# Attention in runs of eight score and eight value units, with four score slots turning over all eight PSUM banks

## The chip, the core and the metric

The kernel runs on one core of one Trainium2 chip. The metric is the device time of one launch in microseconds (us), less is better. The engines named below are TensorE (PE, with its weight loads shown apart as PEld), VectorE (DVE), ScalarE (ACT), GpSimd (POOL) and SyncE (SP), which issues the DMAs.

## What is computed

Gated cross-attention (16 heads of width 64, 2 batches, 1024 queries, 2048 keys) and then a gated int8 layer. Cut to its core:

```python
lat = layer_norm(latents); ctx = layer_norm(context)
q = heads(lat @ Wq);  k, v = heads(split(ctx @ Wkv));  k = apply_rope(k, cos, sin)
attn = jnp.clip(jnp.einsum('bhnd,bhsd->bhns', q, k) * scale, -11.0, 11.0)
attn = softmax(attn, axis=-1)
x = x + tanh(g_xattn) * (heads_back(jnp.einsum('bhns,bhsd->bhnd', attn, v)) @ Wo + bo)
x = x + tanh(g_ffn) * int8_matmul(_layernorm(x), rhs)
```

## The kernel before

Three stages run one after the other: `projections` (Q, K and V, written to scratch in HBM), `attention`, and `output` (the matmul with Wo, layer norm, quantising and the int8 layer).

`attention` loops over 16 pairs of heads (2 batches, 8 pairs each); `pair(n, slot)` is written once for each engine, with pairs 2 to 13 in a loop on the chip and pairs 0, 1, 14 and 15 written out. A pair is 32 units: two halves of 512 queries, and in each half 16 steps of 128 keys. One unit is two heads' scores of 128 keys by 512 queries. Each engine works through its own list in order, and semaphores tie the lists together:

- PE, `scores`: six matmuls for each unit (three terms, two heads side by side on the array's upper and lower 64 rows) into one score slot of two PSUM banks. There are three slots (`BANKS`), so unit u waits until ACT has read unit u - 3 (semaphore `exped`).
- ACT, `exps`: the exponential of a unit, from the slot into `prob` in SBUF.
- DVE, `clip` and `add_probs`: for each batch of four units one clip over 4096 columns, and the additions that build the softmax's denominators in `prob_sum` (two for each batch, one for the first batch of a half).
- PE, `values`: two matmuls for each unit, which the trace shows as four records (two heads side by side on the array's columns), added up over the 16 steps of a half in the bank `value_ps`. `sums` then sums `prob_sum` over the partitions into the bank `sum_ps`.
- ACT copies `value_ps` to `o_raw` and `sum_ps` to `sum_row`. SP stores the sums to HBM and loads them back spread over the partitions; DVE joins their two parts and takes the reciprocal (`reciprocals`); SP sends that through HBM again to broadcast it; DVE multiplies (`normalise`); SP stores the result.

PE's list alternates: the scores of batch b (four units), then the values of batch b - 1, eight times in a pair, with `sums` twice. DVE's `prob` has two buffers, one batch each. SP's list for a pair (`after`) holds the stores and loads just named, and between the reciprocals of half 0 and the sums of half 1 the load of K, Q and V for the pair after next (ten DMAs, 4 MB). The last pair's end is done in `output`, where POOL does the `normalise`.

Of the kernel before, what the change touches and what calls it, by code (L numbers as in the profile page):

```python
# [12 lines left out]
P = 128  # L13
# [26 lines left out]
def flamingo_kernel(  # L40
# [22 lines left out]
    sum_scr = nc.dram_tensor("sum_scr", (ALLPAIRS, 2, 4, CH), F32, kind="Internal").ap()  # L63
# [10 lines left out]
    with ExitStack() as ctx:  # L74
# [45 lines left out]
        late = Late(sb, sem, o_raw, o_out)  # L120
# [15 lines left out]
class Late:  # L136

    def __init__(self, sb, sem, o_raw, o_out):
        self.o_in = sb("o_in", [P, 2, OT, P])
        self.o_hi = sb("o_hi", [P, 2, OT, P], F32R)  # L140
        self.wo_hi = sb("wo_hi", [P, OT, DIM], F32R)
# [4 lines left out]
        self.o_raw = o_raw  # L146
        self.o_out = o_out
        self.recip = sb("recip", [P, NQ])
        self.sum_row = sb("sum_row", [P, CH])
        self.sum_sq = sb("sum_sq", [P, 2, 4, CH // P])  # L150
        self.sum_both = sb("sum_both", [P, 2, 2, CH // P])
# [7 lines left out]
        self.sum_joined = sem("sum_joined")  # L159
# [3 lines left out]
        self.o_copied = sem("o_copied")  # L163
        self.o_made = sem("o_made")
        self.o_stored = [sem(f"o_stored{i}") for i in range(2)]

class PairEnds:
# [4 lines left out]
    def store_sums(self, sp, n, half):  # L172
        late = self.late
        sp.wait_ge(late.sum_copied, 2 * n + half + 1)
        sp.dma_start(self.sum_scr[n, half], late.sum_row[0:P:SUM_ROWS, :]).then_inc(late.sum_stored, 16)

    def load_sums(self, sp, n, half):
        late = self.late
        sp.wait_ge(late.sum_stored, 16 * (2 * n + half + 1))
        sp.dma_start(late.sum_sq[:, half, :, :], self.sum_scr[n, half].rearrange("g (p j) -> p g j", p=P)  # L180
                     ).then_inc(late.sum_in[half], 16)
# [21 lines left out]
    def reciprocals(self, dve, n, half):  # L203
        late = self.late
        turn = 2 * n + half
# [6 lines left out]
        dve.reciprocal(late.rec_sq[:, half, :, :], late.sum_both[:, half, :, :]).then_inc(late.rec_made, 1)  # L212

    def normalise(self, eng, n, half):
# [3 lines left out]
        eng.wait_ge(late.o_copied, 2 * n + half + 1)  # L218
# [780 lines left out]
def attention(nc, ctx, load_pair, k_st, q_st, v_st, kqv_in, v_stored, late, ends, gate_tanh, bo, ready,  # L999
# [3 lines left out]
    BATCH_UNITS = 4  # L1003
    UNITS = 2 * STEPS
    BATCHES = UNITS // BATCH_UNITS
    HALF_BATCHES = BATCHES // 2
    BANKS = 3
    ADDS = 2 * HALF_BATCHES - 1
# [3 lines left out]
    prob = sb("prob", [P, 2, BATCH_UNITS, 2 * CH])  # L1012
# [15 lines left out]
    def first(n, k=1):  # L1028

        return isinstance(n, int) and n < k  # L1030

# [13 lines left out]
    def _(sp):  # L1045
        def load(n, slot, b, pair):

            quad, j = sp.snap(pair // 2), sp.snap((pair % 2) * 2)
            if not first(n, 2):
                sp.wait_ge(valued, BATCHES * (n - 1))  # L1050
# [17 lines left out]
        def load_prepared():  # L1068
# [4 lines left out]
            for part, tile in ((0, late.wo_hi), (1, late.wo_lo)):  # L1073
                sp.dma_start(tile[:, :, :].bitcast(F32), ready.wo_scr[part].rearrange("(t p) n -> p t n", p=P)
                             ).then_inc(late.prepared_in, 16)
# [17 lines left out]
        after(n, (BATCH - 1, PAIRS - 2), (BATCH - 1, PAIRS - 3))  # L1093
        for half in range(2):
# [9 lines left out]
    def _(pe):  # L1104
        def scores(n, slot, b):
            if b == 0:
                pe.wait_ge(kqv_in[slot], KQV * (n // 2 + 1))
            for u in range(b * BATCH_UNITS, (b + 1) * BATCH_UNITS):
                half, s = divmod(u, STEPS)
                cols = slice(half * CH, (half + 1) * CH)  # L1110
                if u >= BANKS:
                    pe.wait_ge(exped, UNITS * n + u - BANKS + 1)
                elif not first(n):
                    pe.wait_ge(exped, UNITS * n - (UNITS - 1 - u) % BANKS)
                for t, (k_part, q_part) in enumerate(TERMS):
                    for a in range(2):
                        rows = slice(a * DHEAD, (a + 1) * DHEAD)
                        last = pe.matmul(score_ps[:, u % BANKS, a, :], k_st[slot][rows, k_part, s * P:(s + 1) * P],  # L1118
# [3 lines left out]
        def values(n, slot, b):  # L1122
            pe.wait_ge(clipped, BATCHES * n + b + 1)
            if b % HALF_BATCHES == 0 and not (first(n) and b == 0):
                pe.wait_ge(late.o_copied, 2 * n + b // HALF_BATCHES)
            for i in range(BATCH_UNITS):
                s = (b * BATCH_UNITS + i) % STEPS
                for a in range(2):
                    rows = slice(a * DHEAD, (a + 1) * DHEAD)
                    last = pe.matmul(value_ps[rows, :], v_st[slot][:, s, rows], prob[:, b % 2, i, a * CH:(a + 1) * CH],  # L1130
                                     start=(s == 0), stop=(s == STEPS - 1))
            last.then_inc(valued, 1)

        def sums(n, half):

            pe.wait_ge(added, ADDS * (2 * n + half + 1))
            if not (first(n) and half == 0):
                pe.wait_ge(late.sum_copied, 2 * n + half)
            for j in range(2):
                for a in range(2):  # L1140
                    row = (2 * j + a) * SUM_ROWS
                    last = pe.matmul(sum_ps[row:row + SUM_ROWS, :], ones[:, 0:SUM_ROWS], prob_sum[:, half, j, a, :],  # L1142
                                     start=True, stop=True)
            last.then_inc(summed, 1)

        def pair(n, slot):
            for b in range(BATCHES):
                scores(n, slot, b)
                if b >= 1:
                    values(n, slot, b - 1)  # L1150
                elif not first(n):
                    values(n - 1, 1 - slot, BATCHES - 1)
                if b == 1 and not first(n):
                    sums(n - 1, 1)
                if b == HALF_BATCHES + 1:
# [3 lines left out]
        values(ALLPAIRS - 1, 1, BATCHES - 1)  # L1159
# [3 lines left out]
    def _(act):  # L1163
        def exps(n, b):
            for u in range(b * BATCH_UNITS, (b + 1) * BATCH_UNITS):
                if u % BATCH_UNITS == 0 and not (first(n) and b < 2):

                    act.wait_ge(valued, BATCHES * n + b - 1)
                    act.wait_ge(added, ADDS * (2 * n + (b - 2) // HALF_BATCHES) + 2 * ((b - 2) % HALF_BATCHES) + 1)
                act.wait_ge(scored, UNITS * n + u + 1)  # L1170
                act.activation(prob[:, b % 2, u % BATCH_UNITS, :], score_ps[:, u % BANKS, :, :], ACT.Exp, scale=SCALE  # L1171
                               ).then_inc(exped, 1)

        def copy_values(n, half):
            act.wait_ge(valued, BATCHES * n + HALF_BATCHES * (half + 1))
            if not first(n):
                act.wait_ge(late.o_made, 2 * n + half - 1)
            act.activation(late.o_raw[:, half * CH:(half + 1) * CH], value_ps[:, :], ACT.Copy).then_inc(late.o_copied, 1)

        def copy_sums(n, half):  # L1180
# [3 lines left out]
            act.activation(late.sum_row[:, :], sum_ps[:, :], ACT.Copy).then_inc(late.sum_copied, 1)  # L1184

        def pair(n, slot):
            for b in range(BATCHES):
                if b == 1 and not first(n):
                    copy_values(n - 1, 1)
                if b == HALF_BATCHES + 1:  # L1190
                    copy_values(n, 0)
                if b == 2 and not first(n):
                    copy_sums(n - 1, 1)
                if b == HALF_BATCHES + 2:
                    copy_sums(n, 0)
                exps(n, b)
                if isinstance(n, int) and n == ALLPAIRS - 2 and b == 6:
# [7 lines left out]
        copy_values(ALLPAIRS - 1, 1)  # L1205
# [3 lines left out]
    def _(dve):  # L1209
        def clip(n, b):  # L1210
            tile = prob[:, b % 2, :, :]
            dve.wait_ge(exped, UNITS * n + (b + 1) * BATCH_UNITS)
# [363 lines left out]
```

## Time and profile before

| | |
|---|---|
| median of 3 runs | 1465.24 us (1463.15 to 1466.81) |
| span of the profiled execution | 1465.0 us |
| that execution's own time | no number is given apart from its span |
| attention, first score matmul to last sums | 465.5 to 1344.9 us |
| one pair of heads inside the loop | 54.5 to 54.6 us |
| PE, DVE, ACT busy over the span | 98%, 87%, 48% |

The span is the time from the first to the last instruction of the profiled execution. A busy share says only that the engine had an instruction in it: PE's matmuls overlap each other in the trace, so 98% is not a measure of how well the array is used. The span's sections are read by their windows, since `attention` alone is 879 of 1465 us.

### The profile page before, as it was taken

Reading aid. Unit: us, or ns where it says so; the run is one execution under the profiler, and the core shown is the slowest. Engines: PE = TensorE matmul, PEld = TensorE weight load, DVE = VectorE, ACT = ScalarE, POOL = GpSimd, SP = SyncE. Lnnn points to the kernel's source line nnn. Section 1 sums busy time; section 2 is a strip of 40 time slices with the busy share of each in tenths; the row PEclk is TensorE's granted clock in tenths of the full one; section 3 lists DMA queues with packets and bytes.
Section 4 is the critical chain, followed back from the end, with each engine's and each line's share of the span. In section 5 each row is a group of like instructions: output and inputs, shape, how many; then the busy total and the mean of one; then the engine's idle time right before and its main releaser. Section 6 shows DMA issues by size and latency. Waiting matters only on the chain. (4 is left out here: it accounts for less than half of the span.)

```text
span 1465.0 us, 22445 instructions
## 1 busy us (share of the span) xinstructions
PE 1440.9 (98%) x7938; PEld 871.0 (59%) x7938; DVE 1267.7 (87%) x1112; ACT 704.3 (48%) x821; POOL 101.8 (7%) x66
## 2 busy tenths in 40 slices
PE   8999999999999999999999999999999999999997
PEld 7887888888887444444444444444444444444774
DVE  6757878878765999999999999999999999996997
ACT  4432222222133565565565655655656656654342
POOL 0400000000000000000000000000000000001775
PEclk9999999999999999999999999999999999999998
DMA  8788777766867255451451452452452352403552
GB/s 279 276 273 263 249 253 242 243 219 234 269 189 238 68 130 181 124 130 40 121 129 44 115 129 48 111 129 52 107 129 58 101 130 58 103 16 91 159 168 87
DMA packets 156991, 219.22 MB, mean 150 GB/s; under 512 B 39696, under 2 KB 89872, under 8 KB 149776
## 3 DMA queue, kind: packets, MB, share of 16 engines
q1 hardware_dynamic: 152816, 212.55, 49.9%
q10 hardware_dynamic: 4128, 6.04, 1.1%
q8 instruction: 29, 0.48, 0.1%
q14 instruction: 18, 0.15, 0.0%
HBM read 133.70 MB, written 84.84 MB: 149 GB/s over the span
## 5 line engine op out<-in xcount | busy, mean ns | idle before, releaser
L1171 ACT ACTIVATE prob<-score_ps 128x1024 f32<-128x1024 f32 x512 | 483.2, 1032 | 199.1 <-PE score_ps L1118 199.1
L1130 PE MATMUL value_ps<-prob,v_st 128*64 128x512 f32 x2048 | 467.7, 598 | 1.2 <-DVE prob L1213 1.2
L1229 DVE TENSOR_TENSOR prob_sum<-prob_sum,prob 128x2048 f32<-128x2048 f32 x192 | 440.1, 2292 | 13.5
L1118 PE MATMUL score_ps<-q_st,k_st 64*128 64x512 f32 x3072 | 395.1, 403 | 2.1 <-PEq L112 2.1
L1118 PEld LDWEIGHTS score_ps<-q_st,k_st 64*128 64x128 f32 x3072 | 272.9, 185 | 172.6 <-issue 105.6
L1213 DVE TENSOR_SCALAR prob<-prob 128x4096 f32<-128x4096 f32 x128 | 292.6, 2286 | 42.2 <-ACT prob L1171 40.0
L1130 PEld LDWEIGHTS value_ps<-prob,v_st 128*64 128x64 f32 x2048 | 135.6, 136 | 267.9 <-issue 265.4
L886 DVE TENSOR_TENSOR k_cos<-k_raw,rope 128x1024 f32<-128x1024 f32 x32 | 39.2, 1224 | 57.2 <-ACT k_raw L716 57.2
L1538 POOL MEMSET unround<- 128x1 f32 x1 | 0.1, 98 | 1271.1 <-POOLq L122 1271.1
L716 ACT ACTIVATE k_raw<-proj_ps 128x1024 f32<-128x1024 f32 x31 | 31.9, 1028 | 107.9 <-PE proj_ps L245 107.0
L725 ACT ACTIVATE v_out<-proj_ps 128x1024 f32<-128x1024 f32 x31 | 31.9, 1029 | 105.6 <-PE proj_ps L245 105.6
L1225 DVE TENSOR_TENSOR prob_sum<-prob 128x2048 f32<-128x2048 f32 x32 | 73.4, 2292 | 1.8
L245 PE MATMUL proj_ps<-tok_hi,wkv_hi 128*128 128x512 f32 x248 | 66.5, 390 | 2.8 <-DVE q_lo L853 2.8
L245 PE MATMUL proj_ps<-tok_lo,wkv_hi 128*128 128x512 f32 x248 | 67.1, 393 | 0.0
L245 PE MATMUL proj_ps<-tok_hi,wkv_lo 128*128 128x512 f32 x248 | 67.0, 392 | 0.0
L245 PE MATMUL proj_ps<-wkv_hi,tok_hi 128*128 128x512 f32 x248 | 66.3, 389 | 0.0
L245 PE MATMUL proj_ps<-wkv_hi,tok_lo 128*128 128x512 f32 x248 | 66.3, 389 | 0.0
L245 PE MATMUL proj_ps<-wkv_lo,tok_hi 128*128 128x512 f32 x248 | 66.3, 389 | 0.0
L1184 ACT ACTIVATE sum_row<-sum_ps 128x512 f32<-128x512 f32 x32 | 19.2, 599 | 94.1 <-PE sum_ps L1142 94.1
L245 PEld LDWEIGHTS proj_ps<-tok_hi,wkv_hi 128*128 128x128 f32 x248 | 46.8, 189 | 12.9 <-issue 3.2
L245 PEld LDWEIGHTS proj_ps<-tok_lo,wkv_hi 128*128 128x128 f32 x248 | 47.1, 190 | 9.9
L245 PEld LDWEIGHTS proj_ps<-tok_hi,wkv_lo 128*128 128x128 f32 x248 | 46.8, 189 | 9.7
(125 smaller groups left out, 1312.7 us busy)
## 6 DMA issues: line engine op xcount, KB each, us to landing
k_st<-k_scr SPq DMA_DIRECT2D x128, 256.0 KB, 6.2
k_scr<-k_hi SPq DMA_DIRECT2D x64, 256.0 KB, 2.9
v_scr<-v_out SPq DMA_DIRECT2D x32, 512.0 KB, 3.8
k_scr<-k_lo SPq DMA_DIRECT2D x64, 256.0 KB, 4.6
q_st<-q_scr SPq DMA_DIRECT2D x16, 1024.0 KB, 10.8
v_st<-v_scr SPq DMA_DIRECT2D x16, 1024.0 KB, 13.7
q_scr<-q_hi SPq DMA_DIRECT2D x32, 256.0 KB, 5.3
q_scr<-q_lo SPq DMA_DIRECT2D x32, 256.0 KB, 5.7
```

The lines of the kernel that those rows point to most:

```text
L245: last = pe.matmul(acc, s, m, start=(n == 0), stop=(n == len(terms) - 1))
L716: act.activation(k_raw[:, j % 2, :, :], banks(what, j, order), ACT.Copy).then_inc(k_copied, 1)
L725: act.activation(v_out[:, j, :], banks(what, j, order), ACT.Copy).then_inc(v_copied, 1)
L886: last = dve.tensor_tensor(made[:, :, :], k_raw[:, s, :, :], rope[:, slot, f:f + 1, :].broadcast_to((P, 2, CH)), ALU.mult)
L1118: last = pe.matmul(score_ps[:, u % BANKS, a, :], k_st[slot][rows, k_part, s * P:(s + 1) * P], q_st[slot][rows, q_part, cols], start=(t == ...
L1130: last = pe.matmul(value_ps[rows, :], v_st[slot][:, s, rows], prob[:, b % 2, i, a * CH:(a + 1) * CH], start=(s == 0), stop=(s == STEPS - 1))
L1171: act.activation(prob[:, b % 2, u % BATCH_UNITS, :], score_ps[:, u % BANKS, :, :], ACT.Exp, scale=SCALE).then_inc(exped, 1)
L1184: act.activation(late.sum_row[:, :], sum_ps[:, :], ACT.Copy).then_inc(late.sum_copied, 1)
L1213: dve.tensor_scalar(tile, tile, CLIP_LOW, CLIP_HIGH, ALU.max, ALU.min).then_inc(clipped, 1)
L1225: dve.tensor_tensor(total, halves[0], halves[1], ALU.add).then_inc(added, 1)
L1229: dve.tensor_tensor(total, total, halves[j], ALU.add).then_inc(added, 1)
L1538: pool.memset(unround[:, :], -ROUND).then_inc(unround_set, 1)
```

## The change

PE now computes the scores of eight units in one go and then the values of eight units (`RUN`), four times in a pair. `prob` holds two buffers of eight units. The three score slots and the two banks for values and sums become four slots that share all eight PSUM banks: run r starts its units at slot r, and the values of run r - 1 go into the slot that run r reads first and no longer needs (`value_bank`), once ACT has read the fifth unit of the run (`freed`). The sums go into the second bank of such a slot (`sum_bank`).

Since a slot is given back after each run, the values of a half (two runs) are no longer added up in PSUM: ACT copies each run's part, to `o_raw` and `o_rest`, and DVE adds them (`join`; POOL for the last pair). The sums, in turn, are now added up in PSUM over both parts, in 256 columns on four strips of the array, so the joining addition on DVE is gone from `reciprocals`. To make room in SBUF, `wo_hi` lies over `k_st0` and is loaded after pair 14's values instead of early.

DVE still clips and adds in parts of four units (`PART`), with the same tile shapes as before.

```diff
 class PairEnds:
     def reciprocals(self, dve, n, half):
...
-        dve.tensor_tensor(late.sum_both[:, half, :, :], late.sum_sq[:, half, 0:2, :], late.sum_sq[:, half, 2:4, :],
-                          ALU.add).then_inc(late.sum_joined, 1)
-        dve.wait_ge(late.sum_joined, turn + 1)
...
+    def join(self, eng, n, half):
+        late = self.late
+        cols = slice(half * CH, (half + 1) * CH)
+        eng.wait_ge(late.o_copied, 4 * n + 2 * half + 2)
+        eng.tensor_tensor(late.o_raw[:, cols], late.o_raw[:, cols], late.o_rest[:, cols], ALU.add
+                          ).then_inc(late.o_joined, 1)
 def attention(...):
-    BATCH_UNITS = 4
+    RUN = 8
+    SLOTS = 4
+    PART = 4
...
-    score_ps = ps("score_ps", [P, BANKS, 2, CH])
-    value_ps = ps("value_ps", [P, CH])
-    sum_ps = ps("sum_ps", [P, CH])
+    score_ps = ps("score_ps", [P, SLOTS, 2, CH])
+    def value_bank(r):
+        return score_ps[:, (r + 1) % SLOTS, 0, :]
+    def sum_bank(r):
+        return score_ps[:, (r + 1) % SLOTS, 1, 0:SUM_COLS]
...
     def load(n, slot, b, pair):
-                sp.wait_ge(valued, BATCHES * (n - 1))
+                sp.wait_ge(valued, RUNS * (n - 1))
...
     def scores(n, slot, r):
+                bank = (r + i) % SLOTS
+                if i >= SLOTS:
+                    pe.wait_ge(exped, UNITS * n + u - SLOTS + 1)
+                elif i < SLOTS - 1 and not start:
+                    pe.wait_ge(exped, UNITS * n + u - SLOTS + 2)
+                elif i == SLOTS - 1 and not start:
+                    pe.wait_ge(exped, UNITS * n + r * RUN - SLOTS + 1)
+                    if not (first(n) and r == 1):
+                        pe.wait_ge(late.o_copied, RUNS * n + r - 1)
+                        if r % 2:
+                            pe.wait_ge(late.sum_copied, 2 * n + r // 2)
...
     def values(n, slot, r, freed):
+            pe.wait_ge(exped, freed)
+            for i in range(RUN):
+                if i % PART == 0:
+                    pe.wait_ge(clipped, PARTS * n + (r * RUN + i) // PART + 1)
...
     def exps(n, r):
+            if not (first(n) and r < 2):
+                act.wait_ge(valued, RUNS * n + r - 1)
+                act.wait_ge(added, ADDS * (2 * n + (r - 2) // 2) + (ADDS if r % 2 else 2 * RUN_PARTS - 1))
...
     def pair(n, slot):      # vector
+                if b == 0 and not first(n):
+                    ends.join(dve, n - 1, 0)
...
+                if b == 4 and not first(n):
+                    ends.join(dve, n - 1, 1)
 def output(...):            # gpsimd, turn 5
                 for half in range(2):
+                    ends.join(pool, LAST, half)
```

On PE, in pair 1 as it is written out, the list read before (`score_ps<-q_st,k_st` are scores, `value_ps<-prob,v_st` values, the last number counts matmuls):

```order
L1118 MATMUL score_ps<-q_st,k_st 128x512 x24
L1130 MATMUL value_ps<-prob,v_st 64x512 x8
L1118 MATMUL score_ps<-q_st,k_st 128x512 x24
L1130 MATMUL value_ps<-prob,v_st 64x512 x8
L1142 MATMUL sum_ps<-prob_sum,ones 32x512 x4
```

and at the same place it now reads (values and sums, too, are written to `score_ps`):

```order
L1141 MATMUL score_ps<-q_st,k_st 128x512 x48
L1153 MATMUL score_ps<-prob,v_st 64x512 x16
L1164 MATMUL score_ps<-prob_sum,ones 32x256 x8
L1141 MATMUL score_ps<-q_st,k_st 128x512 x48
L1153 MATMUL score_ps<-prob,v_st 64x512 x16
```

Two alternations of 24 score and 8 value matmuls have become one of 48 and 16; the sums are eight matmuls of 256 columns instead of four of 512.

On DVE, at the start of pair 1 (`prob<-prob` is a clip, `prob_sum` the additions, `o_out<-o_raw,recip` the `normalise` of pair 0), the list read before:

```order
L207 TENSOR_TENSOR sum_both<-sum_sq 128x8
L212 RECIPROCAL rec_sq<-sum_both 128x8
L1213 TENSOR_SCALAR prob<-prob 128x4096
L1225 TENSOR_TENSOR prob_sum<-prob 128x2048
L1213 TENSOR_SCALAR prob<-prob 128x4096
L1229 TENSOR_TENSOR prob_sum<-prob_sum,prob 128x2048 x2
L221 TENSOR_TENSOR o_out<-o_raw,recip 128x512
```

and now:

```order
L209 RECIPROCAL rec_sq<-sum_sq 128x8
L1239 TENSOR_SCALAR prob<-prob 128x4096
L1252 TENSOR_TENSOR prob_sum<-prob 128x2048
L215 TENSOR_TENSOR o_raw<-o_raw,o_rest 128x512
L1239 TENSOR_SCALAR prob<-prob 128x4096
L1256 TENSOR_TENSOR prob_sum<-prob_sum,prob 128x2048 x2
L225 TENSOR_TENSOR o_out<-o_raw,recip 128x512
```

Clips and additions are the same in number and shape; in each half a small addition over 8 columns goes and a `join` over 512 columns comes.

## Rows read from the trace of the kernel before

**Rows 1.** Windows: stretch, its us, busy us by engine, then granted PE clock, DMA.
```profile
900.00:1000.00 100.00, 100.00 (x622) 47.40 (x620) 94.43 (x52) 60.06 (x67) 0.00 (x0) 1.00 0.42 103
```

**Rows 2.** Timeline of PE, from 900.3 us: start, us until its end, instructions, count.
```profile
900.58 3.04 PE L1118 MATMUL score_ps<-q_st,k_st 64*128 64x512 f32 x24
903.56 3.65 PE L1130 MATMUL value_ps<-prob,v_st 128*64 128x512 f32 x16
907.14 3.06 PE L1118 MATMUL score_ps<-q_st,k_st 64*128 64x512 f32 x24
...
913.71 1.06 PE L1142 MATMUL sum_ps<-prob_sum,ones 128*32 128x512 f32 x8
914.71 3.05 PE L1118 MATMUL score_ps<-q_st,k_st 64*128 64x512 f32 x24
```

**Rows 3.** Timeline of PE's weight loads in the same stretch; in brackets idle time before.
```profile
900.58 1.91 PEld L1118 LDWEIGHTS score_ps<-q_st,k_st 64*128 64x128 f32 x18 [0.81 <-issue]
902.66 0.53 PEld L1118 LDWEIGHTS score_ps<-q_st,k_st 64*128 64x128 f32 x6 [0.18 <-ACT prob L1171]
...
904.04 0.14 PEld L1130 LDWEIGHTS value_ps<-prob,v_st 128*64 128x64 f32 x2 [0.28 <-issue]
904.47 0.14 PEld L1130 LDWEIGHTS value_ps<-prob,v_st 128*64 128x64 f32 x2 [0.29 <-issue]
```

**Rows 4.** Timeline of ACT in the same stretch.
```profile
901.58 3.77 ACT L1171 ACTIVATE prob<-score_ps 128x1024 f32<-128x1024 f32 x4 [2.80 <-PE score_ps L1118]
```

**Rows 5.** Lines by form, 465 to 1346 us: busy us, mean ns, idle before.
```profile
L1171 ACT ACTIVATE prob<-score_ps 128x1024 f32<-128x1024 f32 x512 | 483.2, 1032 | 199.1 <-PE score_ps L1118 199.1
```

**Rows 6.** Timeline of DVE, from the end of a pair over half of the next.
```profile
906.35 0.20 DVE L212 RECIPROCAL rec_sq<-sum_both 128x8 f32<-128x8 f32 x1
...
933.42 0.16 DVE L207 TENSOR_TENSOR sum_both<-sum_sq 128x8 f32<-128x8 f32 x1
933.62 0.20 DVE L212 RECIPROCAL rec_sq<-sum_both 128x8 f32<-128x8 f32 x1
933.74 2.28 DVE L1213 TENSOR_SCALAR prob<-prob 128x4096 f32<-128x4096 f32 x1
...
939.22 2.29 DVE L1213 TENSOR_SCALAR prob<-prob 128x4096 f32<-128x4096 f32 x1 [0.88 <-ACT prob L1171]
...
946.19 0.68 DVE L221 TENSOR_TENSOR o_out<-o_raw,recip 128x512 f32<-128x512 f32 x1
946.79 2.29 DVE L1213 TENSOR_SCALAR prob<-prob 128x4096 f32<-128x4096 f32 x1
...
953.74 2.28 DVE L1213 TENSOR_SCALAR prob<-prob 128x4096 f32<-128x4096 f32 x1
...
966.51 2.29 DVE L1213 TENSOR_SCALAR prob<-prob 128x4096 f32<-128x4096 f32 x1 [0.90 <-ACT prob L1171]
```

**Rows 7.** Timeline of SP's DMA issues around a pair's start.
```profile
910.33 4.06 SPq L103 DMA_DIRECT2D k_st<-k_scr  x8
...
929.13 0.39 SPq L180 DMA_DIRECT2D sum_sq<-sum_scr  x1
```

**Rows 8.** DMA issues: count, KB each, median us from issue to landing.
```profile
sum_sq<-sum_scr SPq DMA_DIRECT2D x32, 8.0 KB, 1.9
```

**Rows 9.** Timeline of DVE, its first clip and last additions in attention.
```profile
471.17 2.29 DVE L1213 TENSOR_SCALAR prob<-prob 128x4096 f32<-128x4096 f32 x1 [11.75 <-ACT prob L1171]
...
1339.11 4.62 DVE L1229 TENSOR_TENSOR prob_sum<-prob_sum,prob 128x2048 f32<-128x2048 f32 x2
```

**Rows 10.** Timeline of the output stage around POOL's last `normalise`.
```profile
1379.97 2.55 POOL L221 TENSOR_TENSOR o_out<-o_raw,recip 128x512 f32<-128x512 f32 x2
...
1386.20 0.75 DVE L1454 SCALAR_TENSOR_TENSOR x_mid<-wo_ps,gate_tanh,x_bias 128x512 f32<-128x512 f32 x1 [0.89 <-POOL x_bias L1526]
...
1392.32 0.72 ACT L1432 ACTIVATE y_int<-y_clip,unround 128x512 bf16<-128x512 f32 x1 [3.10 <-DVE y_clip L1493]
...
1394.86 0.40 PE L1390 MATMUL turn_ps<-ident_bf,y_int 128*128 128x128 bf16 x4
```

More of the change, by code:

```diff
@@ L163, in __init__ @@
         self.o_copied = sem("o_copied")
+        self.o_joined = sem("o_joined")
         self.o_made = sem("o_made")
@@ L1093, in _ @@
         after(n, (BATCH - 1, PAIRS - 2), (BATCH - 1, PAIRS - 3))
+        sp.wait_ge(valued, RUNS * (n + 1))
+        sp.dma_start(late.wo_hi.bitcast(F32), ready.wo_scr[0].rearrange("(t p) n -> p t n", p=P)
+                     ).then_inc(late.prepared_in, 16)
         for half in range(2):
@@ L1104, in _, with scores @@
     def _(pe):
-        def scores(n, slot, b):
-            if b == 0:
+        def scores(n, slot, r):
+            if r == 0:
                 pe.wait_ge(kqv_in[slot], KQV * (n // 2 + 1))
-            for u in range(b * BATCH_UNITS, (b + 1) * BATCH_UNITS):
+            start = first(n) and r == 0
+            for i in range(RUN):
+                u = r * RUN + i
                 half, s = divmod(u, STEPS)
                 cols = slice(half * CH, (half + 1) * CH)
[L1111 to L1114, printed above, removed]
+                bank = (r + i) % SLOTS
[9 more added lines that the diff above has]
+                            pe.wait_ge(late.sum_copied, 2 * n + r // 2)
                 for t, (k_part, q_part) in enumerate(TERMS):
@@ L1117, in scores, with values @@
                         rows = slice(a * DHEAD, (a + 1) * DHEAD)
-                        last = pe.matmul(score_ps[:, u % BANKS, a, :], k_st[slot][rows, k_part, s * P:(s + 1) * P],
+                        last = pe.matmul(score_ps[:, bank, a, :], k_st[slot][rows, k_part, s * P:(s + 1) * P],
                                          q_st[slot][rows, q_part, cols], start=(t == 0), stop=(t == len(TERMS) - 1))
                 last.then_inc(scored, 1)
[L1122 to L1127, printed above, removed]
+        def values(n, slot, r, freed):
+            pe.wait_ge(exped, freed)
+            for i in range(RUN):
+                if i % PART == 0:
+                    pe.wait_ge(clipped, PARTS * n + (r * RUN + i) // PART + 1)
+                s = (r * RUN + i) % STEPS
                 for a in range(2):
                     rows = slice(a * DHEAD, (a + 1) * DHEAD)
-                    last = pe.matmul(value_ps[rows, :], v_st[slot][:, s, rows], prob[:, b % 2, i, a * CH:(a + 1) * CH],
-                                     start=(s == 0), stop=(s == STEPS - 1))
+                    last = pe.matmul(value_bank(r)[rows, :], v_st[slot][:, s, rows],
+                                     prob[:, r % 2, i, a * CH:(a + 1) * CH], start=(i == 0), stop=(i == RUN - 1))
             last.then_inc(valued, 1)
@@ L1231, in pair @@
         def pair(n, slot):
-            for b in range(BATCHES):
+            for b in range(PARTS):
                 clip(n, b)
@@ L1535, in turn @@
                 for half in range(2):
+                    ends.join(pool, LAST, half)
+                for half in range(2):
                     ends.normalise(pool, LAST, half)
```

121 lines of the change are left out of this document (61 added, 60 removed).

## The prediction

> **What bounds the kernel now.** I read the windows first, since attention is a stage of its own. In 100 us of it PE is busy for 100.00 us, DVE for 94.43, ACT for 60.06, at a granted clock of 1.00 [rows 1]. So PE is the bound there and DVE stands close behind. Next I read PE's timeline, to see what a period is made of [rows 2]. The scores of four units start at 900.58 and the values follow at 903.56, 2.98 us later; the next scores start at 907.14, after 3.58 us of values. A period is 6.56 us; with sums in it (913.71 to 914.71) it is 1.00 longer. Eight periods and two sums make a pair: 8 x 6.56 + 2.0 = 54.5 us, as measured.
>
> How much of a period is streaming, and how much is the turn from one kind of matmul to the other? The weight loads give the pitch [rows 3]. Two value records lie side by side, and the next two start 0.43 us later (904.04, 904.47), so 16 records need 8 x 0.43 = 3.43 of their 3.58 us: 0.15 for the turn. For scores, nine side-by-side loads begin within 1.91 - 0.18 us; leaving out the first, which is loaded ahead by about 0.1, they come every 0.23 us, so 12 need 2.76 of 2.98: 0.22 for the turn. One alternation thus costs 0.37 us, and a pair has eight.
>
> Then I read DVE's timeline, since DVE is what PE would run into [rows 6]. Half a pair, from the clip at 939.22 to that at 966.51, takes 27.29 us, of which DVE stood idle only once, 0.90 us waiting for ACT's exponentials. An instruction that does not wait starts 0.08 before its predecessor's shown end (946.19 + 0.68 against 946.79), so that wait may have cost 0.98. Without it half a pair is 26.3 to 26.4, a pair **52.6 to 52.8 us**, against PE's 54.5. DVE has less than 2 us to spare.
>
> The Trainium skill, Perfetto Trace Analysis, section Identifying the Most-Contended Engine, says that occupancy is a fair measure for VectorE but matmul busy time is none for TensorE. By its first half, 94.43% leaves DVE 3.0 us in a pair of 54.5, and DVE's floor would be 51.5. The trace leaves DVE less. A clip of 2.29 us and two additions of 4.62, less the 0.08, make 6.83, but from clip to clip it takes 6.95 (946.79 to 953.74) [rows 6, 9]: in each of eight batches DVE idles 0.12 us with its own work in hand. The sum goes by the timeline; the other floor is the last rival.
>
> **The change, part by part.**
>
> *PE.* Four alternations in a pair instead of eight. By the turns alone a run of eight would take 2 x 6.56 - 0.37 = 12.75 us. But eight units need four slots twice, so ACT has a say. The first exponential starts 1.00 us after the first score matmul (901.58 against 900.58); they follow each other every (3.77 - 1.03)/3 = 0.91 us and last 1.03 [rows 2, 4, 5]. Unit 7 needs the slot of unit 3, read at 1.00 + 3 x 0.91 + 1.03 = 4.76; PE itself gets there at about 0.1 + 7 x 0.69 = 4.9: no wait worth counting. The values need the fifth exponential, done at 1.00 + 4 x 0.91 + 1.03 = 5.67, and a load follows its release by 0.05 (901.58 + 1.03 against 902.66) [rows 3]: 5.72. PE's own work gives 2 x 2.98 - 0.22 = 5.74. Both ends meet, so scores take 5.74 and values 2 x 3.58 - 0.15 = 7.01: **12.75 us a run**. If turning cost nothing and the 0.37 belonged to something that stays, a run would take 13.12. I take the first, since the pitches are seen directly.
>
> Sums: each strip of the array still streams 512 columns of both parts, 2 x 256 instead of 1 x 512, so I keep 1.00 us each [rows 2]. A pair on PE: 4 x 12.75 + 2 x 1.0 = **53.0 us**.
>
> *DVE.* `sum_both` goes: 933.42 to 933.62, 0.20 us, twice a pair. A `join` comes twice; it is an addition of the shape and place of `normalise`, which takes 0.60 (946.19 to 946.79) [rows 6]. Clips and additions stay. A pair on DVE: 52.6 to 52.8 - 0.4 + 1.2 = **53.4 to 53.6 us**. This is above PE's 53.0, so DVE becomes the bound, and some 0.5 us of PE's gain in each pair is lost to it.
>
> *Does DVE really run without a wait?* `prob` now holds two runs. When DVE finishes run r - 2, ACT may begin run r at once and needs 3 x 0.91 + 1.03 = 3.8 us for four units, while DVE still has run r - 1 to do, two clips and three or four additions, 11.5 us at least (6.95 from one clip with two additions to the next, 946.79 to 953.74, and 2.3 less for the first of a half). DVE should work without a break from its first clip.
>
> *ACT* copies four value parts in a pair instead of two; it idled 199.1 us before exponentials [rows 5], and the copies fall into the 1.00 us before a run's first one. The slot they free is that of unit 3, wanted 2 us into the run. Free of cost.
>
> *SP's queue.* The K, Q and V load waits for `valued`, which now comes 6.2 us later after a pair's start (12.75 against 6.56). Behind it in the queue stand the sums of half 1, and DVE's second reciprocal waits for these. Before: reciprocal of half 0 at 906.35, loads at 910.33, the sums' reload issued at 929.13, landed about 1.9 later at 931.0 [rows 6 to 8], 24.7 us after that reciprocal; DVE took its second one at 933.62. After the change DVE starts pair 0 about 1.0 + 3.8 = 4.8 us behind PE; PE lacks an earlier pair's values and sums there (8.0 us), DVE only 2.5 (below), so it starts pair 1 some 4.8 + 51.0 - 45.0 = 10.8 us behind. The loads wait for the reciprocal's trip (10.8 + 4.0), then, not for `valued` at 12.75, and the same 24.7 us holds against half a pair of DVE's work, 26.3 + 0.6 - 0.2 = 26.7 us. The slack is 2 us; with none left each us would cost DVE a us a pair.
>
> *`wo_hi`* is loaded within pair 15, whose 50 us cover it: nothing.
>
> *The output stage.* POOL gets two joins at turn 5 beside the two `normalise`, which take 2.55 us there [rows 10], so another 2.55. x_mid waited for POOL already (0.89 us at 1386.20), so the chain behind shifts: y_int at 1392.32 would end at 1392.32 + 0.72 + 2.55 = 1395.6, and PE's transposes wanted it at 1394.86. PE waits 0.7 us; I count 0.8, bounds 0 and 2.55.
>
> **The sum.** DVE's first clip is at 471.17 and its last addition ends at 1339.11 + 4.62 = 1343.73 [rows 9]; PE's sums follow as before. After: 16 x 53.4 to 53.6, less 2.5 for pair 0, which has no earlier pair's two joins, two `normalise` and reciprocal, less 0.1 for pair 15: 851.8 to 855.0, so it ends at 1323.0 to 1326.2. That saves 17.5 to 20.7, less 0.8: 16.7 to 19.9. The profiled span is 1465.0, the median 1465.24, so both give 1445 to 1448.5; I say **1447 us**.
>
> **The rivals.**
>
> *PE stays the bound (12 in 100).* A run takes more than 12.75, because the scores wait for slots or the turn is cheaper than the pitches say. From 12.9 on (4 x 12.9 + 2.0 = 53.6) PE sets the pace; at 13.0 a pair is 54.0, 0.5 less than now: 8 us gained, 1457. The pitch of the scores speaks against it, ACT's timing leaves little room for it.
>
> *It does not do what it says (8 in 100).* The 0.37 belongs to each four units, not to the turn: run 13.12, pair 54.5, POOL's 0.8 on top: 1466. Within 0.3% of before.
>
> *The sums come back too late (6 in 100).* The reload behind 4 MB of K, Q and V lands later than 26.7 us after the first reciprocal. DVE then stalls in some 13 pairs. The whole turns slower once 13 such stalls exceed the 18 us gained, at a slip of 2.0 + 1.4 = 3.4 us; at 5 us it is 13 x 3.0 - 18 = 21 slower, 1486. Against it: from issue to reload was 18.8 us, and DVE's lag cannot shrink while DVE is the bound.
>
> *The clock falls (3 in 100).* PE now waits for DVE in each pair, some 0.5 us. If the granted clock fell from its upper level, 2.4 GHz, to 1.2 in 5 us of each pair, PE would lose 2.5 us, a pair would take 55.5, the whole 1482. Rows speak against it: the clock stood at 1.00 throughout [rows 1]. The Trainium skill, TensorE: Matmul & The Clock Gate, section A second HAM failure mode: psum-queue depth-cycling, describes such a loss where PE goes around PSUM's banks and idles briefly between groups. No row here shows it.
>
> *DVE's short gaps close (3 in 100).* With a floor of 94.43% of 54.5 = 51.5 [rows 1], DVE after is at 51.5 - 0.4 + 1.2 = 52.3, PE's 53.0 sets the pace, and 16 x 1.5 = 24 us less 0.8 are saved: 1442. This is what the occupancy rule above gives; the gaps come back in every batch, though.
>
> **How the numbers follow.** My forecast gets 68 in 100. The range, 1442 to 1458, takes in the floor's bounds, POOL's, the last rival, and a PE-bound pair up to 54.0; outside lie about 17 in 100. A measurement of this kernel tells about 0.3% (4.4 us) from no change. Faster: 68 + 3 + 12 = 83; same: 8; slower: 6 + 3 = 9.
>
> **What would show it.** In the profile after, a pair takes 53.4 to 53.6 us between the same clips in the second half of attention; DVE's wait for ACT (0.9 each half) is gone; PE instead waits for DVE at the sums or the values; score runs take 5.7 and value runs 7.0; attention's last addition ends near 1325. Wrong would be a pair of 54 or more with PE without a wait, or DVE idle before its reciprocals.

## The result and the profile after

The changed kernel takes 1443.3 us (median of 4 runs, 1442.2 to 1444.0) against 1465.6 us for the kernel before on the same chip (4 runs, 1463.2 to 1466.8): a ratio of 0.985, 95% interval 0.9834 to 0.9866. So it is 1.5% faster, by 22 us. 1447 had been predicted, with a range of 1442 to 1458. The profiled execution took 1443.9 us, its span is 1442.0 against 1465.0.

The span's three pieces, each from the first and last instructions of DVE in attention (before [rows 9], after the next group):

| us | before | after | difference | predicted |
|---|---|---|---|---|
| start to DVE's first clip | 471.17 | 470.07 | -1.1 | 0 |
| first clip to the end of the last addition | 872.56 | 851.10 | -21.5 | -17.5 to -20.7 |
| from there to the end of the span | 121.27 | 120.83 | -0.4 | +0.8 |

DVE's timeline of the kernel after, its first clip and its last additions (start, us until its end):

```profile
470.07 2.29 DVE L1239 TENSOR_SCALAR prob<-prob 128x4096 f32<-128x4096 f32 x1 [10.87 <-ACT prob L1195]
...
1316.55 4.62 DVE L1256 TENSOR_TENSOR prob_sum<-prob_sum,prob 128x2048 f32<-128x2048 f32 x2
```

All but 1.5 us of the gain lies in attention. The window that answers to [rows 1]:

```profile
900.00:1000.00 100.00, 99.74 (x664) 52.91 (x664) 97.62 (x52) 64.09 (x74) 0.00 (x0) 1.00 0.41 103
```

DVE's share rose from 94.43 to 97.62, PE still looks full, the granted clock is 1.00 as before. Where each engine's pair stands is told by the timelines. PE's, which answers to [rows 2]; the sums at 898.79 and 952.19 are those of the same half in two pairs that follow each other:

```profile
898.79 1.07 PE L1164 MATMUL score_ps<-prob_sum,ones 128*32 128x256 f32 x16
...
912.64 5.79 PE L1141 MATMUL score_ps<-q_st,k_st 64*128 64x512 f32 x48
918.47 7.09 PE L1153 MATMUL score_ps<-prob,v_st 128*64 128x512 f32 x32
925.49 1.07 PE L1164 MATMUL score_ps<-prob_sum,ones 128*32 128x256 f32 x16
926.49 5.80 PE L1141 MATMUL score_ps<-q_st,k_st 64*128 64x512 f32 x48
...
952.19 1.07 PE L1164 MATMUL score_ps<-prob_sum,ones 128*32 128x256 f32 x16
```

No row has a bracket: none of these matmuls waits for another engine (some of their weight loads do, for ACT, as told below). A score run lasts 5.83 (912.64 to 918.47), a value run 7.02, the sums 1.00, and a pair is 952.19 - 898.79 = **53.40 us**. DVE's timeline over the same half (half a pair is 921.45 to 948.20), which answers to [rows 6]:

```profile
921.34 0.20 DVE L209 RECIPROCAL rec_sq<-sum_sq 128x8 f32<-128x8 f32 x1
921.45 2.24 DVE L1239 TENSOR_SCALAR prob<-prob 128x4096 f32<-128x4096 f32 x1
923.82 2.29 DVE L1252 TENSOR_TENSOR prob_sum<-prob 128x2048 f32<-128x2048 f32 x1
926.02 0.68 DVE L215 TENSOR_TENSOR o_raw<-o_raw,o_rest 128x512 f32<-128x512 f32 x1
926.63 2.29 DVE L1239 TENSOR_SCALAR prob<-prob 128x4096 f32<-128x4096 f32 x1
...
933.60 0.68 DVE L225 TENSOR_TENSOR o_out<-o_raw,recip 128x512 f32<-128x512 f32 x1
934.20 2.29 DVE L1239 TENSOR_SCALAR prob<-prob 128x4096 f32<-128x4096 f32 x1
936.61 4.62 DVE L1256 TENSOR_TENSOR prob_sum<-prob_sum,prob 128x2048 f32<-128x2048 f32 x2
941.14 2.29 DVE L1239 TENSOR_SCALAR prob<-prob 128x4096 f32<-128x4096 f32 x1
...
948.20 2.24 DVE L1239 TENSOR_SCALAR prob<-prob 128x4096 f32<-128x4096 f32 x1
```

DVE has no bracket in this half either; before, it waited for ACT once in each half. Its pairs, from first clip to first clip, are 50.3 (pair 0), 52.7 (pair 1), 53.9, then 53.4 and 53.6 in turn to pair 13, and 52.7 in pairs 14 and 15. **So PE at 53.4 and DVE at 53.5 run side by side, and neither waits for the other.** The waits of attention confirm it: DVE's for ACT were 40.0 us in 33 places before and are one now, ahead of the first clip.

```profile
DVE prob L1239 <- ACT prob L1195: 10.9, 1, 10.9
```

### The profile page after: what moved, and what is told of

Same layout as the page of the kernel before. It is cut to its first block and busy times, and to the rows that moved or that the text cites. A ratio compares the mean times of both kernels' runs of the same rounds, so it can differ in the third digit from the quotient of the medians.

```text
span 1442.0 us, 22959 instructions
## 1 busy us (share of the span) xinstructions
PE 1418.5 (98%) x8194; PEld 899.6 (62%) x8194; DVE 1273.6 (88%) x1110; ACT 710.4 (49%) x853; POOL 104.4 (7%) x68
## 5 line engine op out<-in xcount | busy, mean ns | idle before, releaser
L1195 ACT ACTIVATE prob<-score_ps 128x1024 f32<-128x1024 f32 x512 | 476.1, 1055 | 25.0 <-PE score_ps L1141 25.0
L1153 PE MATMUL score_ps<-prob,v_st 128*64 128x512 f32 x2048 | 453.4, 595 | 1.5
L1256 DVE TENSOR_TENSOR prob_sum<-prob_sum,prob 128x2048 f32<-128x2048 f32 x192 | 440.1, 2292 | 14.5 <-DVE prob L1239 1.8
L1141 PE MATMUL score_ps<-q_st,k_st 64*128 64x512 f32 x3072 | 373.3, 395 | 3.0 <-PEq L112 2.1
L1141 PEld LDWEIGHTS score_ps<-q_st,k_st 64*128 64x128 f32 x3072 | 283.2, 184 | 104.0 <-issue 40.4
L1153 PEld LDWEIGHTS score_ps<-prob,v_st 128*64 128x64 f32 x2048 | 145.0, 137 | 281.0 <-issue 274.6
L1239 DVE TENSOR_SCALAR prob<-prob 128x4096 f32<-128x4096 f32 x128 | 291.3, 2276 | 10.9 <-ACT prob L1195 10.9
L1203 ACT ACTIVATE o_rest<-score_ps 128x512 f32<-128x512 f32 x32 | 19.2, 599 | 145.3 <-PE score_ps L1153 145.3
L1203 ACT ACTIVATE o_raw<-score_ps 128x512 f32<-128x512 f32 x32 | 19.2, 601 | 143.8 <-PE score_ps L1153 143.8
L1252 DVE TENSOR_TENSOR prob_sum<-prob 128x2048 f32<-128x2048 f32 x32 | 73.4, 2293 | 2.8
```

What stands on the lines that cost most here:

```text
L1141: last = pe.matmul(score_ps[:, bank, a, :], k_st[slot][rows, k_part, s * P:(s + 1) * P], q_st[slot][rows, q_part, cols], start=(t == 0), s ...
L1153: last = pe.matmul(value_bank(r)[rows, :], v_st[slot][:, s, rows], prob[:, r % 2, i, a * CH:(a + 1) * CH], start=(i == 0), stop=(i == RUN ...
L1195: act.activation(prob[:, r % 2, i, :], score_ps[:, (r + i) % SLOTS, :, :], ACT.Exp, scale=SCALE).then_inc(exped, 1)
L1203: act.activation((late.o_rest if rest else late.o_raw)[:, half * CH:(half + 1) * CH], value_bank(r), ACT.Copy).then_inc(late.o_copied, 1)
L1239: dve.tensor_scalar(tile, tile, CLIP_LOW, CLIP_HIGH, ALU.max, ALU.min).then_inc(clipped, 1)
L1252: dve.tensor_tensor(total, halves[0], halves[1], ALU.add).then_inc(added, 1)
```

## The experiments

After the result the first theory was that of the prediction: DVE alone sets the pace at 53.4 to 53.6 us a pair, and PE, which would need 53.0, follows it. The rival: PE's own run got longer than predicted and PE is a bound too, at 53.4. Four runs on one chip (the kernel before there: 1463.8 us, 13 runs) tell them apart: relieve DVE alone, PE alone, both, and give PE its turns back.

**DVE relieved.** The joins are gone, and with them the second run's values of each half. `normalise` then waits for the copies alone, and POOL's two joins in the output stage go too.

```diff
-                if b == 0 and not first(n):
-                    ends.join(dve, n - 1, 0)
...
-                if b == 4 and not first(n):
-                    ends.join(dve, n - 1, 1)
```

> The changed kernel without the join on DVE and POOL: normalise takes the first run's values alone, so the second run's values are left out of the result. DVE has 1.2 us less to do in a pair. First theory (DVE's floor sets the pace, and PE could go at 53.0 us a pair): DVE drops to 52.3, PE's 53.0 sets the pace, about 15 x 0.45 = 7 us less, 1436. Rival (PE's own run of 12.85 us, 53.4 a pair, is as long as DVE's 53.5, and both set the pace): a pair stays at 53.4, 1442 to 1443.

Measured: 1441.9 us (1440.5 to 1443.4), ratio 0.9852 (0.9835 to 0.9869): what the changed kernel has. DVE lost 1.2 us of work a pair and gave most of it back in waits. Its waits from 475 to 1310 us:

```profile
DVE prob L1239 <- ACT prob L1195: 7.4, 15, 0.9
DVE rec_sq L209 <- DMA sum_sq<-sum_scr: 5.9, 13, 1.2
```

PE's sums still come every 26.70 us. The first theory falls: PE does not need 53.0, it needs 53.4.

**PE relieved.** Only the first of the two parts of `prob_sum` is summed, so PE has 8 sum matmuls a half instead of 16.

```diff
-            for j in range(2):
+            for j in range(1):
...
-                                         start=(j == 0), stop=(j == 1))
+                                         start=True, stop=True)
```

> The changed kernel with the sums' matmuls over the first part of prob_sum alone, so half of the denominators is left out. PE has 2 x 0.43 = 0.86 us less to do in a pair. If PE alone set the pace, 15 x 0.86 = 13 us less, 1430. If DVE sets it, alone or together with PE, no change: 1442 to 1443, with PE now waiting.

Measured: 1441.9 us (1439.9 to 1443.3), ratio 0.9846 (0.9829 to 0.9863). PE's half pairs (from one half's sums to the next half's) are 26.27 in the first five pairs; its lead over DVE grows, and then it waits for DVE's additions at the sums, and its half pairs become 26.7 to 26.9, DVE's pace. PE's timeline there:

```profile
912.96 7.09 PE L1153 MATMUL score_ps<-prob,v_st 128*64 128x512 f32 x32
920.58 0.64 PE L1164 MATMUL score_ps<-prob_sum,ones 128*32 128x256 f32 x8 [0.54 <-DVE prob_sum L1256]
921.15 5.80 PE L1141 MATMUL score_ps<-q_st,k_st 64*128 64x512 f32 x48
```

**Both relieved**, by both edits, which leave out what they leave out above.

> The two before together (second run's values and half of the denominators left out). First theory: PE at 53.0 - 0.86 = 52.1, DVE at 52.3, a pair 52.3, about 15 x 1.1 = 17 us less, 1426. Rival (both engines are bound): PE at 53.4 - 0.86 = 52.55 sets the pace, 15 x 0.86 = 13 us less, 1430, although neither of the two alone gave more than a us or two.

Measured: 1427.7 us (1424.2 to 1428.0), ratio 0.9746 (0.9727 to 0.9764). Neither relief alone moved the time, both together take 14 us more off it: two bounds, 0.1 us apart. PE sets the pace now, at 26.27 for each half: 52.55 a pair, as the rival had it, against 52.1 by the first theory. DVE is close behind it and so its slack on the sums' trip through HBM is used up now and then:

```profile
DVE rec_sq L209 <- DMA sum_sq<-sum_scr: 4.1, 4, 3.2
```

**The turns given back.** A small score matmul in the middle of each value run makes PE turn four times more in a pair, as before; the rest of the change stays.

```diff
             for i in range(RUN):
...
+                if i == PART:
+                    pe.matmul(score_ps[:, (r + 1) % SLOTS, 1, 0:32], k_st[slot][0:DHEAD, 0, 0:P],
+                              q_st[slot][0:DHEAD, 0, 0:32], start=True, stop=True)
```

> The changed kernel with one small score-like matmul (64 rows, 128 columns of weights, 32 columns streamed) in the middle of each value run, which writes a part of PSUM that nothing reads; so PE turns eight times in a pair again, all else as it is. If a turn between the kinds costs the 0.37 us read from the pitches, four of them and 0.1 for each matmul make 1.9 us a pair: 55.3, about 15.5 x 1.9 = 29 us more, 1472. If turning costs nothing and only the matmul itself counts (0.05), 0.2 us a pair: 1446.

Measured: 1463.1 us (10 runs, 1461.6 to 1466.5), ratio 0.9999 (0.9989 to 1.0009): the whole gain is gone with four more turns in a pair. PE's timeline:

```profile
901.46 3.65 PE L1156 MATMUL score_ps<-prob,v_st 128*64 128x512 f32 x16
905.04 0.28 PE L1151 MATMUL score_ps<-q_st,k_st 64*128 64x32 f32 x1
905.25 3.65 PE L1156 MATMUL score_ps<-prob,v_st 128*64 128x512 f32 x16
908.84 1.07 PE L1167 MATMUL score_ps<-prob_sum,ones 128*32 128x256 f32 x16
```

The value run is 7.38 (901.46 to 908.84) instead of 7.02, so an insertion costs 0.36: 0.21 until the values go on (905.04 to 905.25), and 0.15 more in the values, whose halves take 3.58 and 3.59, as [rows 2] had them. The small matmul's own share of this was not measured apart; by its 32 columns, against 512 in 0.43 us [rows 3], I estimate 0.03. The expected time was too high because I had taken the inserted matmul's length apart from its turn. The Trainium skill, TensorEngine Tiling (Array Packing), section Key Properties, says that changing the array's tiling mode drains TensorE. The scores here use 64 rows by 128 columns and the values 128 by 64 (the numbers behind MATMUL in the rows), and the 0.36 us agree with such a drain.

**Was DVE's floor before where the prediction had it?** Four runs on another chip (before there: 1463.9 us, 7 runs). The first adds work to DVE in the kernel before.

```diff
                 add_probs(n, b)
+                if b in (0, 2, 4, 6):
+                    dve.tensor_tensor(late.extra_out[:, :], late.extra_in[:, :], late.extra_in[:, :], ALU.add)
```

> The kernel before, with four more 128x512 additions per pair on DVE (into a tile that nothing reads). Such an addition takes 0.61 us of DVE, as the joins of the changed kernel show, so 2.4 us per pair. If the DVE floor of the kernel before was the 52.7 us per pair of the prediction, DVE now needs 55.1 against the 54.5 of PE: 16 x 0.6 = 10 us more, about 1473 us (1470 to 1476), and DVE's waits for ACT nearly gone. Rival: the gaps of DVE between instructions close under load, and its floor is its busy time alone, 51.5: then it needs 53.9, PE still sets 54.5, and the time stays at 1464 (1461 to 1466).

Measured: 1471.8 us (1467.8 to 1473.3), ratio 1.0051 (1.0031 to 1.0071). DVE's pairs in the loop are 55.1 and 55.4 in turn, mean 55.26; less 4 x 0.61 that is 52.8, at the upper end of the predicted 52.6 to 52.8. A floor of 51.5 by the busy share would have left the time as it was. Gaps of 0.1 us between DVE's own instructions don't close under load here. By the rule cited in the prediction (the Trainium skill, Perfetto Trace Analysis, section Identifying the Most-Contended Engine), that occupancy is a fair measure for VectorE, the floor would be 51.5. Measured it is 52.8, and the measurement decides.

**What are these gaps?** In the changed kernel DVE's pairs 1, 14 and 15, which are written out, are 0.8 us shorter than those of the loop on the chip. Two batches of a written-out pair, from clip to clip:

```profile
1254.63 2.29 DVE L1239 TENSOR_SCALAR prob<-prob 128x4096 f32<-128x4096 f32 x1
1256.95 4.62 DVE L1256 TENSOR_TENSOR prob_sum<-prob_sum,prob 128x2048 f32<-128x2048 f32 x2
1261.48 2.29 DVE L1239 TENSOR_SCALAR prob<-prob 128x4096 f32<-128x4096 f32 x1
```

Clip to addition takes 2.32 here against 2.41 in the loop (934.20 to 936.61 above). Once in each turn of the loop, which is two pairs, an addition waits 0.25 behind its clip instead of 0.12. In the loop the numbers that DVE waits for are worked out in registers; written out they are constants. So all sixteen pairs of PE, ACT and DVE were written out:

```diff
-        with eng.Fori(1, ALLPAIRS // 2 - 1) as i:
+        for i in range(1, ALLPAIRS // 2 - 1):
```

> The changed kernel with the sixteen pairs of PE, ACT and DVE written out, in place of fourteen... two before, two behind and a loop on the chip for the twelve between. If PE and DVE both set the pace (53.4 and 53.5 us per pair), DVE's pair falls to the 52.74 us that its written-out pairs already show, PE keeps 53.41, and DVE's lag stops growing: 1441 to 1443 us, the same within what can be measured, with the pairs on DVE at 53.4 and its waits for ACT back. Rival, DVE alone sets the pace: 12 x 0.8 = 9.6 us less, 1433 to 1435.

Measured: 1442.8 us (1442.2 to 1444.1), ratio 0.9859 (0.9843 to 0.9876), as the changed kernel. PE's half pairs stay at 26.70, and DVE waits a little for data again. To see the gain it must meet a PE that is relieved, so the last run joins this edit to the halved sums (which leave out the same as above; the kernel before took 1465.7 us beside it):

> Half the sum matmuls (the sums over the first part of the probabilities alone), with the sixteen pairs of PE, ACT and DVE written out. In the run with half the sums and the loop on the chip, DVE set 53.5 us per pair and PE waited for it. If the 0.8 us between DVE's pairs in the loop and its written-out pairs (52.74) is the price of the loop, every pair now takes 52.74, just above the 52.55 that PE needs: the pass from the first clip to the last addition is 16 x 52.74 = 844 us in place of 851, and the time 1433 to 1436 us. Rival: DVE's gaps come from waits that writing out does not touch; then pairs stay at 53.5 and the time at 1442.

Measured: 1434.1 us (1432.0 to 1435.8), ratio 0.9783 (0.9763 to 0.9803), 0.6% below the halved sums with the loop. Every pair of DVE from pair 1 to pair 14 is 52.74 or 52.75, and the stretch from its first clip to its last addition falls from 851.2 us to 841.5. So the loop cost DVE 0.8 us a pair, for the most part in these gaps. Whether the computed numbers do it, or something else of the loop, was not tried.

**Can POOL take DVE's and PE's surplus?** POOL has nothing to do in attention. First the joins alone, which leave DVE's list:

```diff
+    @block.gpsimd
+    def _(pool):
+        def pair(n, slot):
+            if not first(n):
+                ends.join(pool, n - 1, 0)
+                ends.join(pool, n - 1, 1)
+        all_pairs(pool, pair)
```

> The changed kernel with the joins of the attention stage on POOL, which has nothing else to do there. DVE needs 52.3 us per pair, PE stays at 53.4: 1440 to 1443 us, as the run without the joins. Rival: POOL's additions (1.27 us each for 128x512 in the output stage of the changed kernel, two per pair) slow DVE while they run, at most by their own length: 52.3 + 2.5 = 54.8 us per pair and 1442 + 16 x 1.4 = 1464 us; half of that would be 53.5 and no change from the changed kernel.

Measured: 1453.6 us (1448.3 to 1454.1), ratio 0.992 (0.9899 to 0.9941): 10 us slower than the changed kernel. DVE's pairs are 54.07 long and set the pace. DVE's timeline around one join:

```profile
899.01 2.24 DVE L1239 TENSOR_SCALAR prob<-prob 128x4096 f32<-128x4096 f32 x1
901.40 3.15 DVE L1252 TENSOR_TENSOR prob_sum<-prob 128x2048 f32<-128x2048 f32 x1
```

And POOL's, with the join itself:

```profile
899.57 2.83 POOL L215 TENSOR_TENSOR o_raw<-o_raw,o_rest 128x512 f32<-128x512 f32 x1 [24.21 <-ACT o_rest L1203]
```

A join takes POOL 1.27 us in the output stage (below); here it stands in the trace for 2.83, from within a clip until 1.15 after the clip's end at 901.25. The addition that began at 901.40 takes 3.15 instead of 2.29. This is as if one stood still while the other worked: POOL until the clip was over, the addition until the join was.

Then POOL also folds the two parts of `prob_sum` into one, so that PE has 8 sum matmuls a half without leaving anything out:

```diff
+                pool.wait_ge(added, ADDS * (2 * n + half + 1))
+                pool.tensor_tensor(prob_sum[:, half, 0, :, :], prob_sum[:, half, 0, :, :], prob_sum[:, half, 1, :, :], ALU.add
+                                   ).then_inc(folded, 1)
```

> The joins on POOL, and the two parts of the sum of probabilities folded into one by POOL too (128x1024, two per pair, about 2.5 us each by the 1.27 us of a 128x512 addition), so that PE multiplies 8 sum matmuls per half in place of 16; it computes the whole reference. If both PE and DVE set the pace, relieving both gives what the run with half the sums and no join gave: 52.55 us per pair and 1426 to 1431 us. The fold must be done before PE comes to the sums: DVE's last addition of a half ends 4.1 us ahead of them in the changed kernel, and 6.4 ahead in the run with half the sums and no join, so 2.5 us fit. Rival: POOL's 7.5 us per pair slow DVE while they run; at their whole length DVE would need 59.8 us per pair and the time would be 1545, at a quarter of it 54.2 and 1453.

Measured: 1519.0 us (1517.4 to 1520.5), ratio 1.0375 (1.0358 to 1.0392). DVE's pairs are 58.13, 5.8 more than the 52.3 it needs without joins; POOL's work in a pair was put at 7.5 in the expectation. Its lines by form, 475 to 1310 us (count, busy us, mean ns; in the changed kernel the means are 2292, 2276 and 2293):

```profile
L1256 DVE TENSOR_TENSOR prob_sum<-prob_sum,prob 128x2048 f32<-128x2048 f32 x174 | 411.1, 2363 | 13.0
L1239 DVE TENSOR_SCALAR prob<-prob 128x4096 f32<-128x4096 f32 x116 | 279.2, 2407 | 0.0
L1252 DVE TENSOR_TENSOR prob_sum<-prob 128x2048 f32<-128x2048 f32 x29 | 123.5, 4258 | 2.7
```

2 x 1.97 for the first additions, 8 x 0.13 for the clips and 12 x 0.07 for the others make 5.8. The rival of both expectations was right in kind and I gave it too little weight. The Trainium skill, SBUF — State Buffer, section SBUF: two separate sides, says that VectorE and GpSimd share one pair of ports; a GpSimd instruction that reads SBUF and a VectorE instruction with two SBUF inputs, or in a two-port mode, exclude each other there, the first to start holding the pair for its whole length. The timeline of the join agrees: it ends at 902.40, and the addition, which has two inputs, ends 2.15 us after that (904.55), about the 2.29 it takes alone. In which mode the clip ran, no row tells.

No version was found that computes the whole reference and beats the changed kernel.

## Why the prediction was right, and where it was wrong

**The turn costs 0.37 us, 0.22 and 0.15** (PE): right. Measured with an insertion: 0.36, 0.21 and 0.15. The rival that it belongs to each four units, not to the turn, is out.

**A run of PE is 12.75 us, a pair 53.0**: wrong in size, by 0.4 us a pair, and with it the step "some 0.5 us of PE's gain in each pair is lost to" DVE. A run is 12.85 (912.64 to 925.49). Values (7.02) and sums (1.00) are as predicted; the scores take 5.83 instead of 5.74. PE's weight loads, the last unit of the scores and the first values of that run, which answer to [rows 3]:

```profile
917.48 0.53 PEld L1141 LDWEIGHTS score_ps<-q_st,k_st 64*128 64x128 f32 x6 [0.20 <-ACT prob L1195]
918.46 0.20 PEld L1153 LDWEIGHTS score_ps<-prob,v_st 128*64 128x64 f32 x4 [0.46 <-issue]
```

ACT's timeline of the same run, which answers to [rows 4]:

```profile
913.65 7.44 ACT L1195 ACTIVATE prob<-score_ps 128x1024 f32<-128x1024 f32 x8 [0.29 <-PE score_ps L1141]
```

And ACT's line by form, 465 to 1328 us (count, busy us, mean ns, idle before), which answers to [rows 5]:

```profile
L1195 ACT ACTIVATE prob<-score_ps 128x1024 f32<-128x1024 f32 x512 | 476.1, 1055 | 25.0 <-PE score_ps L1141 25.0
```

The exponentials follow each other every (7.44 - 1.06)/7 = 0.91, as predicted, but each lasts 1.06 instead of 1.03. The fourth ends at 1.01 + 3 x 0.91 + 1.06 = 4.80 after the run's start, where I had 4.76, and the loads of unit 7 go at 4.84 (917.48). "No wait worth counting" missed: these loads wait 0.20 for ACT, and such waits occur some 69 times in attention. But this wait alone does not make the 0.09. In pair 14, which is written out, a run starts at 1246.90; its loads of unit 7 go 0.08 later, at 4.92, and its scores still take 5.84:

```profile
1251.82 0.53 PEld L1141 LDWEIGHTS score_ps<-q_st,k_st 64*128 64x128 f32 x6 [0.28 <-ACT prob L1195]
1252.74 0.20 PEld L1153 LDWEIGHTS score_ps<-prob,v_st 128*64 128x64 f32 x4 [0.39 <-ACT prob L1195]
```

Here the values' first loads wait for ACT as well, and they go 0.05 after the fifth exponential ends at 5.79, which is how the prediction had it, only that it had this exponential end at 5.67. In the run with all pairs written out they wait so 61 times, and PE's half pairs are the same 26.70. In the loop they go 0.11 after the fifth exponential (918.46 against 918.35), and no row names what they wait for. So of the two ends that were to meet, ACT's 5.72 and PE's own 5.74, it is ACT's that came out later where pairs are written out; what holds the loop's scores at 5.83 stays open, as no run changed ACT's pace.

With PE at 53.4 the lead over DVE grows by only 0.1 a pair, and PE never had to wait. It would not have waited "in each pair" at 53.0 either: in the run with halved sums its lead grew for five pairs, to 12 us, before the first wait.

**DVE needs 53.4 to 53.6 a pair and is the bound**: right in the loop (53.4 and 53.6), and the floor before is confirmed at 52.8. But it is a bound beside PE, not alone. That PE's run was mis-sized and the time came out well all the same was luck: DVE's 53.5 stood just above PE's 53.4. Pairs 1, 14 and 15 took 52.7, because the 0.12 us between clip and addition is for the most part the loop's, not the addition's wait "with its own work in hand". These three pairs and pair 0 (50.3 instead of 51.0) are why the pass took 851.1 us and not the 853.4 in the middle of the prediction. These 2.3 us, 1.1 at the start and 1.2 in the output stage account for the 4.7 by which the span, 1442.0, was below the middle of the sum, 1446.7.

**DVE works with no wait from its first clip, and its lag holds the sums' trip**: right in both, but a step on the way was wrong. The trip that I put at 24.7 us: reciprocal at 894.45, sums' reload issued at 917.11, landed about 1.7 later, 24.4 in all, and DVE wants it at 921.34, 26.9 after. The slack was 2.5 us (2 predicted), and it was real: without the joins, and with PE faster, DVE waited for `sum_sq`. The step that failed is "the loads wait for the reciprocal's trip, then, not for `valued`". DVE starts pair 1 only 8.3 us behind PE (520.39 against 512.06), not 10.8, and SP's waits, 540 to 1200 us, show the K, Q and V load waiting for PE's values, which it did not do before:

```profile
SPq L103 <- PE score_ps L1153: 15.1, 11, 2.0
```

The load goes 4.8 after the reciprocal (899.28) instead of 4.0, and from there to the sums' reload it takes 17.8 instead of 18.8. That the two nearly cancel was luck. Without the joins, DVE is only 6.0 behind PE, and the load's wait grows to 45.4 us in the same stretch; this fits DVE's waits for `sum_sq` there.

**The output stage, +0.8**: wrong in sign. POOL's joins do stand ahead of `normalise` with the 2.54 us that were predicted, as POOL's timeline shows:

```profile
1353.63 2.54 POOL L215 TENSOR_TENSOR o_raw<-o_raw,o_rest 128x512 f32<-128x512 f32 x2
1356.13 2.54 POOL L225 TENSOR_TENSOR o_out<-o_raw,recip 128x512 f32<-128x512 f32 x2
```

In the timeline of the other engines, which answers to [rows 10], x_mid waits for POOL 2.60 instead of 0.89:

```profile
1362.36 0.75 DVE L1485 SCALAR_TENSOR_TENSOR x_mid<-wo_ps,gate_tanh,x_bias 128x512 f32<-128x512 f32 x1 [2.60 <-POOL x_bias L1557]
...
1368.48 0.73 ACT L1463 ACTIVATE y_int<-y_clip,unround 128x512 bf16<-128x512 f32 x1 [2.71 <-DVE y_clip L1524]
...
1371.44 0.40 PE L1421 MATMUL turn_ps<-ident_bf,y_int 128*128 128x128 bf16 x4
```

But `y_int` is done at 1369.2, 2.2 us ahead of PE's transposes, so nothing is lost. Counted from the last addition, POOL came to its joins 3.8 us sooner than to `normalise` before (32.5 against 36.2), and ACT's first work on the stage's second load began 2.2 sooner (8.3 against 10.5). Whether that is the cause, and why the load landed sooner, was not tried.

**The start, -1.1**: not predicted, and within what executions differ by. In the eleven traces of this study DVE's first clip lies between 466.7 and 471.5 us, behind a stage that none of the edits touches.

**The rivals.** PE as a bound was given 12 in 100, from a run of 12.9 on: at 12.85 it stands just short of that point. The clock did not fall in the changed kernel (1.00 from 475 to 1320 us), and the sums did not come late. DVE's short gaps did not close under load; writing the pairs out takes a part of them away.

## What to carry to other kernels

A turn between two shapes of matmul had a price here that could be read from the pitch within a run and the time between runs; it can be tested by one small matmul put into a run. Before an engine that is nearly the bound is left at "the other will follow", both floors must be known to 0.1 us a period: where they are equal, an edit to either one shows nothing, and only relieving both tells. A busy share is a lower bound for an engine's floor; the gaps it has in its own work, here those that a loop on the chip brings, belong to the floor.

## What the runs showed of the hardware

An idle POOL is not free help for DVE. Two joins on POOL, 1.27 us each, made DVE's pair 54.07 instead of the 52.3 it needs without joins (53.5 less 1.2): 0.9 us each. The two folds beside them made it 58.13: 2.0 us for each fold, of which POOL's own time, at 1.27 us for half as many columns, is about 2.5.

The granted clock did fall in one run, that with the fold. PE waited 3.71 us for POOL there; windows of the wait and of what follows (columns as above, the granted clock third from the end):

```profile
894.39:901.48 7.09, 7.08 (x32) 2.27 (x32) 6.93 (x5) 2.61 (x3) 0.73 (x1) 1.00 0.11 37
901.48:905.19 3.71, 0.00 (x1) 0.01 (x1) 3.59 (x2) 0.60 (x1) 3.65 (x1) 0.93 0.09 18
905.19:914.37 9.18, 9.18 (x57) 6.44 (x57) 9.00 (x5) 6.11 (x7) 0.00 (x0) 0.65 0.09 23
914.37:921.38 7.01, 7.01 (x34) 2.20 (x32) 6.85 (x4) 2.04 (x3) 0.00 (x0) 1.00 0.10 37
```

PE's timeline behind the wait:

```profile
905.19 1.08 PE L1164 MATMUL score_ps<-prob_sum,ones 128*32 128x256 f32 x8 [3.71 <-POOL prob_sum L1281]
906.20 8.24 PE L1142 MATMUL score_ps<-q_st,k_st 64*128 64x512 f32 x48
```

Behind the wait the clock is 0.50 from 905.2 to 911.0, the lower of its two levels (1.2 and 2.4 GHz), which with the rest gives the mean of 0.65; the scores take 8.24 instead of 5.80. The wait of 0.54 us in the run with halved sums was followed by a score run of 5.80, at the clock of 1.00. Of four waits of 2.76 to 2.93 us in the fold's run, the first two were followed by score runs of 8.19 and 8.13, the others by 5.80 and 5.82, so length alone does not tell which wait costs the clock. In the fold's run the lower clock cost nothing, as DVE set the pace.
